# Gated attention: decays by quarters, norm per chunk, output by block; state-space layer without GpSimd

## What was changed

The projections are made in another order, and the log-sigmoid and running sum go by quarters between their evictions. The activation table for Exp and Ln is loaded explicitly. Gates are projected last. In the loop, VectorE multiplies the chunk's output by the gate as it leaves PSUM, ScalarE squares it, VectorE sums the squares, GpSimd makes the root per chunk, and VectorE scales one chunk later. The tail turns and projects by block of four chunks. In the state-space stage VectorE mixes the first half after scan 17 of 32, the first half's output products are issued between the summing products of the second half, and the small Exp is moved behind a table load.

```diff
 def gla_jobs(g):
-    jobs = [("q", n) ...] + [("k", n) ...] + [("low", n) ...]  (+ z in layer 1, v, gate)
+    if g.layer == 0:
+        return each("k", NBLK) + each("low", NBLK) + v + each("q", NBLK) + gate
+    return each("low", NBLK) + each("z", NBLK) + each("k", NBLK) + each("q", NBLK) + v + gate

 # gla_tensor, tail
-    pe.wait_ge(s["o_read"], TILES)
-    pe.wait_ge(s["o_norm"], 1)
-    (all turns, then pe.wait_ge(s["oT"], n_turn), then all products)
+    turned(0)
+    pe.wait_ge(s["o_read"], TILES)
+    for i in range(1, NBLK):
+        turned(i)
+        projected(i - 1)
+    projected(NBLK - 1)

 # gla_scalar, head
-    (all evictions)
-    if g.layer == 0:
-        A(g.kT[:, :], g.z[:, :], ACT.Sigmoid, scale=-1.0)
-    A(g.soft[:, :], g.z[:, :], ACT.Abs)
-    A(g.soft[:, :], g.soft[:, :], ACT.Exp, scale=-1.0)
-    A(g.soft[:, :], g.soft[:, :], ACT.Ln, bias=1.0).then_inc(s["soft"], 1)
-    decays(0, DECAYS)
+    def soft(i):
+        here = slice(i * BLK, (i + 1) * BLK)
+        act.drain()
+        A(g.soft[:, here], g.z[:, here], ACT.Abs)
+        act.drain()
+        A(g.soft[:, here], g.soft[:, here], ACT.Exp, scale=-1.0)
+        act.drain()
+        A(g.soft[:, here], g.soft[:, here], ACT.Ln, bias=1.0).then_inc(s["soft"], 1)
+    act.preload_act_table_set(EXP_LN)
+    if g.layer == 0:
+        taken("k"); soft(0); soft(1); taken("low"); soft(2); taken("v"); soft(3)
+        decays(0, DECAYS)
+        taken("q")
+        (kT = Sigmoid(-z), four quarters)
+        taken("gate")
+    else:
+        taken("low"); taken("z"); soft(0); taken("k"); soft(1); taken("q"); soft(2); soft(3)
+        decays(0, DECAYS)
+        taken("v")
+        taken("gate")
+    act.preload_act_table_set(EXP_LN)
 # gla_scalar, loop
-        act.wait_ge(s["o_made"], n + 1)
-        A(g.o[:, n, :], m.ps[:, 6, 0:g.vd], ACT.Copy).then_inc(s["o_read"], 1)
+        if g.layer == 1:
+            squares(n)          # waits for o_made n + 1, squares the PSUM bank
+        elif n:
+            squares(n - 1)      # waits for o_read n, squares g.o

 # gla_vector, head
-    dve.wait_ge(s["soft"], 1)
-    V.scalar_tensor_tensor(g.soft[:, :], g.z[:, :], 0.0, g.soft[:, :], ALU.min, ALU.subtract)
-    V.tensor_tensor_scan(g.c[:, :], g.keep[:, :], g.soft[:, :], 0.0, ALU.mult, ALU.add)
+    running(0)                  # the same two, on one quarter
     differences(0, [*LEVEL_OPS, 1])
+    for i in range(1, NBLK):
+        running(i)
+    V.memset(g.at[:, :, :, :], 0.0)
+    dve.wait_ge(s["proj_read"], gla_jobs(g).index(("gate", 0) if g.layer == 0 else ("q", NBLK - 1)) + 1)
 # gla_vector, loop: behind the masks, then behind the state
+    def gated(n):
+        dve.wait_ge(s["o_made"] if g.layer == 0 else s["squared"], n + 1)
+        V.tensor_tensor(g.o[:, n, :], m.ps[:, 6, 0:g.vd], g.gate[:, n, :], ALU.mult).then_inc(s["o_read"], 1)
+        if n:
+            gated(n - 1)
...
+            summed(n - 1)
+            normed(n - 2)
 # gla_vector, tail: the full-width gate, square, sum and scaling go

 # gla_gpsimd
-    pool.wait_ge(s["ms"], 1)
-    (one multiply-add and one power on all chunks)
+    for n in range(TILES):
+        pool.wait_ge(s["ms"], n + 1)
+        ms = g.ms[:, n * g.heads:(n + 1) * g.heads]
+        nc.gpsimd.tensor_scalar(ms, ms, 1.0 / g.dv, EPS, ALU.mult, ALU.add)
+        pool.drain()
+        nc.gpsimd.tensor_tensor(ms, ms, m.nhalf[:, 0:g.heads], ALU.pow).then_inc(s["rms"], 1)

 # ssm_tensor
+            if j == 1 and st >= 2:
+                if st == 2:
+                    pe.wait_ge(s["mixed"], NBLK)
+                for t in range((st - 2) * TILES // (STATES - 2), (st - 1) * TILES // (STATES - 2)):
+                    projected(0, t)
 # ssm_scalar
-    A(f.arate[:, :], f.alog, ACT.Exp)
     act.preload_act_table_set(EXP_LN)
+    A(f.arate[:, :], f.alog, ACT.Exp)
-        if k == STATES + 2: (copy the sums of the first half)
-        if k == STATES + 6: (add f.d)
-def ssm_gpsimd(nc, pool, m, s, f): (two products on 128 x 2048)
 # ssm_vector
+        if k == STATES + 1:
+            mix(0)              # per quarter: y = ps * res; y = (y + d) * xc
```

More of the change, by code:

```diff
@@ L233, in gla_jobs @@
 def gla_jobs(g):
-    jobs = [("q", n) for n in range(NBLK)] + [("k", n) for n in range(NBLK)] + [("low", n) for n in range(NBLK)]
-    if g.layer == 1:
-        jobs += [("z", n) for n in range(NBLK)]
+    each = lambda kind, n: [(kind, i) for i in range(n)]
     per = BLK // g.vd
-    jobs += [("v", n) for n in range(TILES // per)] + [("gate", n) for n in range(TILES // per)]
-    return jobs
+    v, gate = each("v", TILES // per), each("gate", TILES // per)
+    if g.layer == 0:
+        return each("k", NBLK) + each("low", NBLK) + v + each("q", NBLK) + gate
+    return each("low", NBLK) + each("z", NBLK) + each("k", NBLK) + each("q", NBLK) + v + gate
 SPAN4 = BLK
@@ L351, in gla_tensor, with turned, projected @@
     blocks = g.vd // P
-    n_turn = blocks * NBLK
-    pe.wait_ge(s["o_read"], TILES)
-    pe.wait_ge(s["o_norm"], 1)
[L355 to L363, removed]
+    def turned(i):
+        pe.wait_ge(s["o_norm"], 4 * (i + 1))
+        for k in range(blocks):
+            n = i * blocks + k
+            if n >= 4:
+                pe.wait_ge(s["oT"], n - 3)
+            for t in range(4):
+                last = T.transpose(m.ps[:, n % 4, t * P:(t + 1) * P], g.o[:, 4 * i + t, k * P:(k + 1) * P], m.ident)
+            last.then_inc(s["o_turned"], 1)
+    def projected(i):
+        pe.wait_ge(s["oT"], blocks * (i + 1))
         for t in range(4):
@@ L381, in gla_scalar @@
     per = BLK // g.vd
[L382 to L401, removed]
@@ L403, in gla_scalar, with taken @@
-    act.drain()
-    if g.layer == 0:
-        A(g.kT[:, :], g.z[:, :], ACT.Sigmoid, scale=-1.0)
-    A(g.soft[:, :], g.z[:, :], ACT.Abs)
-    act.drain()
-    A(g.soft[:, :], g.soft[:, :], ACT.Exp, scale=-1.0)
-    act.drain()
-    A(g.soft[:, :], g.soft[:, :], ACT.Ln, bias=1.0).then_inc(s["soft"], 1)
-    pairs = g.heads // 2
+    jobs = gla_jobs(g)
+    pairs = g.heads // 2
+    def taken(kind):
+        for n, (job, i) in enumerate(jobs):
+            if job != kind:
+                continue
+            act.wait_ge(s["proj"], n + 1)
+            bank = m.ps[:, n % 8, :]
+            cols = slice(i * BLK, (i + 1) * BLK)
+            if kind == "q":
+                done = (A(g.qT[:, cols], bank, ACT.Silu) if g.layer == 0 else
+                        A(g.qT[:, cols], bank, ACT.Copy, scale=g.qscale))
+            elif kind == "k":
+                done = (A(g.z[:, cols], bank, ACT.Identity, bias=g.zbias) if g.layer == 0 else
+                        A(g.kT[:, cols], bank, ACT.Copy))
+            elif kind == "low":
+                done = A(g.lowT[:, cols], m.ps[0:g.low, n % 8, :], ACT.Copy)
+            elif kind == "z":
+                done = A(g.z[:, cols], bank, ACT.Identity, bias=g.zbias)
+            elif kind == "v":
+                done = A(g.v[:, i * per:(i + 1) * per, :], bank.rearrange("p (a b) -> p a b", a=per), ACT.Copy)
+            else:
+                done = A(g.gate[:, i * per:(i + 1) * per, :], bank.rearrange("p (a b) -> p a b", a=per),
+                         ACT.Sigmoid if g.layer == 0 else ACT.Silu)
+            done.then_inc(s["proj_read"], 1)
@@ L438, in picks, with squares @@
         last.then_inc(s["picked"], 1)
-    decays(0, DECAYS)
+    def squares(n):
+        if n >= 2:
+            act.wait_ge(s["ms"], n - 1)
+        if g.layer == 0:
+            act.wait_ge(s["o_read"], n + 1)
+            A(g.sq[:, n % 2, :], g.o[:, n, :], ACT.Square).then_inc(s["squared"], 1)
+        else:
+            act.wait_ge(s["o_made"], n + 1)
+            A(g.sq[:, n % 2, :], m.ps[:, 6, 0:g.vd], ACT.Square).then_inc(s["squared"], 1)
+    act.preload_act_table_set(EXP_LN)
+    if g.layer == 0:
+        taken("k")
+        soft(0)
+        soft(1)
+        taken("low")
+        soft(2)
+        taken("v")
+        soft(3)
+        decays(0, DECAYS)
+        taken("q")
+        for i in range(NBLK):
+            here = slice(i * BLK, (i + 1) * BLK)
+            A(g.kT[:, here], g.z[:, here], ACT.Sigmoid, scale=-1.0)
+        taken("gate")
+    else:
+        taken("low")
+        taken("z")
+        soft(0)
+        taken("k")
+        soft(1)
+        taken("q")
+        soft(2)
+        soft(3)
+        decays(0, DECAYS)
+        taken("v")
+        taken("gate")
+    act.preload_act_table_set(EXP_LN)
     for n in range(TILES):
@@ L456, in gla_scalar @@
             decays(quarter + 1, ahead[2:])
-        act.wait_ge(s["o_made"], n + 1)
-        A(g.o[:, n, :], m.ps[:, 6, 0:g.vd], ACT.Copy).then_inc(s["o_read"], 1)
+        if g.layer == 1:
+            squares(n)
+        elif n:
+            squares(n - 1)
         if quarter == 0:
             decays(quarter + 1, ahead)
-    for n in range(g.vd // P * NBLK):
-        k, i = divmod(n, NBLK)
+    if g.layer == 0:
+        squares(TILES - 1)
+    blocks = g.vd // P
+    for n in range(blocks * NBLK):
```

(81 more changed lines are left out.)

## The program it belongs to

```python
# layer 0 (2 heads, dv = 64); layer 1 has 4 heads, value width 256
q = silu(x @ Wq); v = x @ Wv
log_f = log_sigmoid(x @ Wk + delta); k = -expm1(log_f)
S = S * exp(g_t) + k_t * v_t ;  o_t = q_t . S        # over 1024 steps
gate = x @ G1 @ G2
o = o * sigmoid(gate)                                # layer 0: gate, then norm
o = o * rsqrt(mean(o * o) + EPS) * norm_w
return o @ Wo
# layer 1
q, k, v, g = x @ Wq * scale, x @ Wk, x @ Wv, x @ Wg
gk = log_sigmoid(x @ gk_w1 @ gk_w2 + b) / 16
o = o * rsqrt(mean(o * o) + EPS) * norm_w * silu(g)  # layer 1: norm, then gate
return o @ Wo
# layer 2
h = exp(dt * A) * h + bx ;  y = sum of h over 16 states
return ((y * res + D) ... * xc) @ W_out             # as the kernel forms it: (y*res + D)*xc
```

## Baseline

| | us |
|---|---|
| median of 3 runs (3218.24 to 3225.94) | 3220.64 |
| the profiled execution: time, span | 3225.6, 3223.5 |
| first gated attention: first projection, first scores of all levels, end of loop, last addition | 39.4, 87.3, 170.2, 198.3 |
| second gated attention: the same | 376.3, 434.0, 563.9, 609.0 |
| state-space: first projection, first scan, end of scans, last addition | 703.2, 738.5, 889.0, 902.8 |
| busy share of the span: TensorE, VectorE, ScalarE, GpSimd | 89%, 72%, 61%, 38% |

### One profiled run, no edit

How to read it: one execution, slowest core, us unless ns; L and a number is a source line. 1 busy time by engine, 2 the same in 40 slices (tenths; PEclk the granted TensorE clock), 3 DMA queues, 4 the chain that set the end, 5 groups by cost and what they waited for, 6 DMA issues and landing times.

```text
span 3223.5 us, 87828 instructions
## 1 busy us (share of the span) xinstructions
PE 2859.0 (89%) x36283; PEld 1721.4 (53%) x36340; DVE 2318.6 (72%) x3904; ACT 1977.2 (61%) x5621; POOL 1217.3 (38%) x853
## 2 busy tenths in 40 slices
PE   4769869477889799999689999999999999999997
PEld 3634557352244333333256666666666666666664
DVE  4840276449940677777589888888888888888885
ACT  4522365136421266666378887888778887888775
POOL 0010000100100111111167766766776676676662
PEclk7579855688999799999889999999999999999999
DMA  2000000000000200000222233222332332322222
GB/s 105 3 1 0 38 2 4 1 1 0 0 1 0 64 24 24 23 22 21 94 67 66 67 79 99 66 73 65 97 79 68 100 79 68 99 64 61 61 68 52
DMA packets 48238, 153.38 MB, mean 48 GB/s; under 512 B 11553, under 2 KB 13857, under 8 KB 45953
## 3 DMA queue, kind: packets, MB, share of 16 engines
q1 hardware_dynamic: 47872, 148.17, 17.5%
HBM read 43.60 MB, written 5.44 MB: 15 GB/s over the span
## 4 chain that ended last, share of the span: by engine, by line
PE 71%; DVE 15%; ACT 7%; issue 3%; DVEq 2%; DMA 1%; POOLq 1%; ACTq 1%; POOL 0%; SPq 0%
PE ps L1549 13%; PE ps L673 7%; PE ps L1567 5%; PE ps L1602 5%; DVE arena L1040 4%; PE ps L1144 4%; PE ps L1172 4%; PE ps L1611 4%; PE ps L1624 4%; PE ps L1159 3%; PE ps L1584 3%; PE ps L1593 2%; PE ps L1630 2%; PE ps L308 2%; DVE arena L2017 1%
## 5 line engine op out<-in xcount | busy, mean ns | idle before, releaser
L1549 PE MATMUL ps<-arena 128*128 128x512 f32 x1152 | 563.6, 612 | 16.4 <-ACTq L1836 15.9
L1901 ACT ACTIVATE arena<-ps,arena 128x64 f32<-128x64 f32 x1536 | 458.8, 318 | 85.8 <-DVE arena L2097 82.0
L2174 POOL TENSOR_TENSOR arena<-arena 128x1024 f32<-128x1024 f32 x190 | 447.4, 2360 | 98.0 <-DVE arena L1986 98.0
L2180 POOL TENSOR_TENSOR arena<-arena 128x2048 f32<-128x2048 f32 x95 | 344.3, 3624 | 225.2 <-ACT arena L1843 220.3
L1309 DVE TENSOR_REDUCE arena<-ps 128x1 f32<-128x512 f32 x512 | 329.3, 686 | 77.5 <-PE ps L1144 72.4
L1271 ACT ACTIVATE arena<-ps 128x1024 f32<-128x1024 f32 x256 | 262.2, 1024 | 178.8 <-PE ps L1159 170.1
L1901 ACT ACTIVATION_READ_ACCUMULATOR arena<-ps,arena 128x1 f32 x1536 | 323.5, 211 | 0.0
L1549 PEld LDWEIGHTS ps<-arena 128*128 128x128 f32 x1152 | 197.8, 191 | 181.9 <-issue 157.6
L1981 DVE TENSOR_TENSOR arena<-ps,arena 128x1024 f32<-128x1024 f32 x192 | 234.0, 1219 | 47.2 <-PE ps L1549 32.9
L1986 DVE TENSOR_TENSOR arena<-ps,arena 128x512 f32<-128x512 f32 x384 | 245.2, 680 | 0.0
L2169 POOL TENSOR_TENSOR arena<-arena 128x512 f32<-128x512 f32 x192 | 200.7, 1046 | 88.0 <-DVE arena L2023 87.5
(11 more groups left out here) (291 smaller groups left out, 5530.1 us busy)
## 6 DMA issues: line engine op xcount, KB each, us to landing
arena<-pack_l SPq DMA_DIRECT2D x144, 256.0 KB
arena<-grow SPq DMA_DIRECT2D x144, 256.0 KB
arena<-in_deep SPq DMA_DIRECT2D x6, 2649.5 KB, 10.4
arena<-pack_l SPq DMA_DIRECT2D x96, 128.0 KB
arena<-grow SPq DMA_DIRECT2D x84, 128.0 KB
arena<-in_rotary SPq DMA_DIRECT2D x6, 1024.0 KB, 7.5
pack_tern<-in_tern SPq DMA_DIRECT2D x2, 2888.0 KB, 10.6
arena<-scr_q SPq DMA_DIRECT2D x96, 48.0 KB
```

The costliest lines, as they stand in the source:

```text
L1549: last = T.matmul(m.ps[0:rows.stop - rows.start, at + half, :], f.xs[t % 2][:, rows], w.wqkv[:, j * INNER + half * BLK:j * INNER + (half + ...
L1901: last = A(f.prob[:, p, :], m.ps[:, 4 + j % 2, i * SPAN:(i + 1) * SPAN], ACT.Exp, bias=f.nmax[t % 2][:, p:p + 1], accum_out=f.rsum[t % 2][ ...
L2174: G.tensor_tensor(f.rot[t % 2][:, here], f.rot[t % 2][:, here], f.sin[:, here], ALU.add)
L2180: G.tensor_tensor(r, r, spread(f.ss[t % 2], DH), ALU.mult).then_inc(s["rotated"], 1)
```

## A guess before measuring

It took three stages to be bound each by a chain across engines, not one busy engine. Terms: 20 + 10 + 22 + 14 + 6 - 10 = 62 us less, so 3158 us, range 3138 to 3180.

## Timing with the edit

The edit saved 2.3% of the run time.

The kernel takes 3149.29 us (median of 3 runs, 3145.29 to 3150.11) where it took 3220.64: a ratio of 0.9769, 95% interval 0.9752 to 0.9785, 71.4 us less. The profiled execution has a span of 3148.3 us, 75.2 less than before.

The account below looks back on a forecast made before the run.

Parts of the forecast that it names:

- Heads: Start of both gated attentions: quarters overlap the projections, first scores start earlier; 10 us less in first layer, 20 in second.
- Tails: After each gated-attention loop: only turns, products by block and last addition remain; 14 us less in first layer, 22 in second.
- about 18 us on TensorE: Second layer's end after the loop: turns and products, per chunk and by block, remain at this length.
- Loops: Both chunk loops: VectorE gains gate, sum and scaling, 0.75 and 1.25 us a chunk, partly hidden; 10 us charged in both.
- ScalarE's dropped wait for the output: First layer's chunk loop: ScalarE's early wait for the output goes; no separate size given.
- State-space: State-space stage: 8.6 us of scan stretching go, 5.8 return as mixing, 2.8 leave the chain; 6 us less in all.
- The rival: Loops and heads: small GpSimd powers and new work stop a pace-setting VectorE, heads give little; near 3228 us; slower 0.02.

## Looking back

### Why the prediction was right, and where it was not

I forecast 3158 us (3138 to 3180), 62 us less than before; the kernel takes 3149.3, ratio 0.9769 (0.9752 to 0.9785).

**The main cause.** In both gated attention stages a serial stretch in which TensorE stood or crept was moved under work that ran anyway. The one part is the norm: gate, squares, sums, powers and scaling left the tail for the loop over chunks. With these alone put back into the tail the kernel took 3182.7 us, and the tails 25.5 and 44.5 us in place of 9.0 and 12.9. The other part, of about the same worth, is the head, where decays are prepared between the projections: with the old heads put back the kernel took 3185.3 us. The two are worth 33.4 and 36.0 us by the times, which were not all taken side by side and are uncertain by some 3 us; by marks in the profiles, 48.1 us of tails less 13.8 of loop makes 34.3, and the heads make 32.0.

**How the terms add up.** By marks in the profiles 75.2 us went, 13.2 more than the 62 forecast. The tails gave 15.6 us more than I had said and the heads 2.0 more, the loops cost 4.0 more, and 0.4 were lost elsewhere. So the forecast was low mainly because the tails were.

**Heads: 10 and 20 us forecast, 12.5 and 19.5 measured.** I said that in the second layer ScalarE's own queue, values and gates last, would set the start of the scores, 413 us on the old clock of that stage, that is 36.7 us after the first projection. They started 37.1 us after it, right behind the last gate. In the first layer I said that ScalarE would still do everything before the scaling starts; there VectorE's scaling did wait 8.0 us for the first gate. Some 2 of that layer's 12.5 us belong to the one profiled execution: its first eight projection matmuls took 3.7 us at a granted clock of 1.00 (the kernel before began at 1.00 too), where three other profiles with the same head show 5.4 to 5.7 us at 0.64 to 0.68 and heads of 38.8 to 39.1 us. Against those the gain is 10.6 to 10.9 us, close to the forecast. Why it works is narrower than the change's "by quarters": with the quarters kept but all projections taken first, the heads shrank by only 2.7 and 2.3 us, and the kernel took 3177.6 us. VectorE's differences, running sums and scalings then come one after another behind the last projection, 19 us busy in the second layer; in the changed kernel much of this runs while projections are still being made and evicted.

**Tails: 14 and 22 us forecast, 19.2 and 32.4 measured.** The mechanism was right and the size of one term off: "about 18 us on TensorE" for turns and products of the second layer. From the first turn to the end of the last product they took 11.7 us (527.52 to 539.21). The 18 us were too many from the start: in the kernel before, with all turns first, the same work took 14.6 us (592.99 to 607.56). Of the some 5 us that the forecast left for what follows the products, 1.5 were needed. The clock helped by a little: TensorE comes straight from the loop, its granted clock went from 0.50 to 1.00 within about 3 us, the first sixteen turns took 2.8 us and a later block's eight 0.87. With the norm back in the tail the first sixteen took 3.7 us at 0.50, and first turn to last addition 14.6 us in place of 12.5. Turning and projecting by block, which I counted with it, is a small part: with all turns first the kernel took 3154.4 us and the tails were 1.8 and 1.7 us longer.

**Loops: 10 us charged for both; 13.8 and 0.2 measured.** That the sum came near was luck; its reasons were wrong twice. The second layer, which I thought the dearer at 1.25 us of new VectorE work a chunk, paid nothing. VectorE took the work in its idle time, of which the part before the state update fell from 20.1 to 8.6 us. By the busy times it had the room because TensorE sets the pace of that loop, which no run tested by itself: TensorE is busy 115.0 of 124.3 us before and 114.6 of 124.6 after, while VectorE's busy time rose from 89.2 to 103.7 us. I had not looked at that. In the first layer I counted ScalarE's dropped wait for the output as a gain. It became the loss: ScalarE's square now stands behind other work of its iteration (copies of the masked scores, exponentials for the next quarter), VectorE sums it in the same iteration, and waited 15.5 us for it in all. With the same sums and scalings one chunk later, in the first layer alone, that wait was 0.2 us, the loop 82.1 in place of 94.2, and the kernel took 3137.8 us. So about 12 of the 13.8 us are that wait, and the new instructions themselves cost some 1.7.

**State-space: 6 us forecast, 6.0 measured.** From the first projection to the first scan 35.3 became 32.6 us, 2.7 less, the table load pair and the small Exp. The scans lost the 8.4 us by which the two GpSimd products stretched them and took in 5.7 us of mixing (743.8 to 749.5): from the first scan to the last sum 150.6 became 147.8. The end, set by VectorE's additions, gained 0.4. This stands on the two profiles; no run undid this stage. Of the table load the Trainium skill, "ScalarE: Activation LUTs", section "What ACT_TABLE_LOAD costs", says that a load takes about 1283 ns, with about 1380 ns of drain on top. The trace agrees on the load, 1.28 us each. It shows no such drain: a load between two evictions of the second layer's head (391.36 us) began some 0.02 us behind the one and the next began 0.02 us behind it, so a switch cost about 1.3 us in all, and the measurement decides.

**The rival: 32 small GpSimd powers and a VectorE that was already the pace-setter, 3228 us.** It did not come. The powers took 0.70 us each in the first loop and 1.01 in the second, and VectorE's products of two SBUF operands in the first loop kept their length: their groups have means of 417 to 420 ns before and after. VectorE was not the pace-setter in the second loop; in the first it waited, not for GpSimd but for ScalarE.

### What to carry to other kernels

Work that sits serially before or behind a loop is cheapest inside it where an engine waits anyway: look at which engine sets the loop's pace and for idle time with a releaser on the others. Here 14.5 us of added VectorE work cost nothing in a loop whose TensorE was busy 93% of the time. Do not plan on the high clock from the absence of pauses alone: this tail reached 1.00 some 3 us after the loop, but that loop itself ran at 0.50 with TensorE busy 92%. When a step is split over two engines inside an in-order loop, let the consumer run one iteration behind the producer; a wait of about one microsecond per chunk cost 12 us here, and moving two steps by one chunk removed it. Cutting a serial chain into quarters gained little here by itself (2.7 and 2.3 us of 12.5 and 19.5): what counted is what else was issued between the quarters.

### What the runs showed of the hardware that I had not expected

A GpSimd instruction beside VectorE cost very different amounts. Two products of 128 x 2048 (4.74 and 4.67 us) lengthened VectorE's scans by 8.4 us in all, nearly their own duration; the longest single scan took 6.55 us in place of 2.26. Powers of 128 x 2 (0.70 us each), beside VectorE's products of two SBUF operands, left the means of those at 417 to 420 ns; the ones that a power covered for more than half took 421 to 425 ns on average, the ones without took 415 to 418. The Trainium skill, "GPSIMD Engine Reference", section "Specifications", says that GpSimd shares its SBUF interfaces with VectorE and contends with VectorE instructions that have two SBUF inputs. The trace agrees for the large products; for the small powers it shows next to nothing, and the measurement decides. Why the powers leave VectorE alone was not tried.
